# A different order of work in the opening of a layernorm, routed linear and attention kernel

### What is the reference?

```python
xn = layernorm(x)                                  # x: (4, 512, 1024)
q, k, v = xn @ Wq, xn @ Wk, xn @ Wv                # 16 heads of 64, rotary, causal softmax
s = attention(q, k, v) @ Wo
xf = xn.reshape(-1, 1024)
routing = softmax(xf @ gate_w.T)                   # 8 experts
in_scale = routing @ in_channel_scale              # (2048, 1024)
out_scale = routing @ out_channel_scale
out = (xf * in_scale) @ sign(weight).T * out_scale + bias
return x + s * silu(out)
```

### Which lines change?

- Ahead of the router ScalarE makes only the full copies of the four x tiles of round 0. Their high and low parts are made later from `xn_full`: the high parts of tiles 0 and 1 and the low parts of all four on VectorE, the high parts of tiles 2 and 3 on ScalarE. The store of the split norms of round 0 is issued later.
- ScalarE takes the second root of the norm ahead of the first sign and the first table copy.
- The scaled blocks of round 0 go through four buffers: two more lie in a free half of `z`. GpSimd makes all eight low parts, as before.
- The first z tile takes its high matmuls before it waits for the low part.
- In round 0 transposes wait for full copies instead of low parts, the next norms come ahead of the results (`z_scale`), and transposes, gate and input scales of round 1 stand at other places between the z matmuls.
- Warm-up matmuls: 22, 6, 2, 7 and 2 instead of 6, 2 and 4, the first ones ahead of the first transposes.

```diff
-WARM = (6, 2, 4)
+WARM = (22, 6, 2, 7, 2)
...
-        X_BANKS = {1: 1, 2: 0, 3: 1}
+        X_BANKS = {1: 1, 2: 0}
...
+        def xs_buffer(r, k):
+            if r == 0 and k % 4 >= 2:
+                return z[:, 1, (k % 2) * SEQ:(k % 2 + 1) * SEQ]
+            return xs_full[:, k % 2, :]
...
-                sp.wait_ge(x_lo, 8 * (j + 1))
+                if j == 0:
+                    sp.wait_ge(first_lo, QT)
+                else:
+                    sp.wait_ge(x_lo, 8 * j)
...
-                if j < 2:
+                if j == 1:
...
+                if j == 0:
+                    store_xn(j)
...
                     if n == 3:
-                        pe.wait_ge(x_lo, b + 1)
-                    elif n >= QT:
-                        pe.wait_ge(x_lo, 2 * (n - 1) + b + 1)
+                        pe.wait_ge(x_full, b + 1)
+                    elif QT <= n <= 2 * QT:
+                        pe.wait_ge(x_full, 2 * (n - 1) + b + 1)
+                    elif n > 2 * QT:
+                        pe.wait_ge(x_lo, low_count(n - 1, b))
...
-                    pe.wait_ge(x_lo, 2 * tiles_in(r))
+                    pe.wait_ge(x_full, 2 * tiles_in(r))
+                    if r >= 2:
+                        pe.wait_ge(x_lo, low_count(tiles_in(r) - 1, 1))
...
-                    if k == 0 and n < 2:
-                        pe.wait_ge(x_lo, (6, 8)[n])
+                    if k == 0 and n == 1:
+                        pe.wait_ge(x_full, 4)
...
-                    if n == 0:
-                        pe.wait_ge(signed, k + 1)
...
+            def first_part(k, part):
+                for o in range(2):
+                    last = pe.matmul(z_ps[0][:, o, :], part[:, k, 0:P], keep["sign_t"][:, k, o * HALF:(o + 1) * HALF],
+                                     start=(k == 0 and part is xs_hi), stop=(k == KT - 1 and part is xs_lo))
+                return last
+            def first_tile():
+                pe.wait_ge(x_full, 6)
+                for k in range(KT + 1):
+                    if k % 4 == 0 and k < KT:
+                        h = k // 4
+                        if h == 1:
+                            pe.wait_ge(osc_sb, 1)
+                        pe.matmul(osc_ps[:], route_t[:, 0, 0:P], keep["chan_out"][:, h * HALF:(h + 1) * HALF],
+                                  start=True, stop=True).then_inc(osc_mm, 1)
+                    if k < KT:
+                        pe.wait_ge(xs_h, k + 1)
+                        pe.wait_ge(signed, k + 1)
+                        first_part(k, xs_hi)
+                    if k + 3 < KT:
+                        in_scale(0, k + 3)
+                    if k >= 1:
+                        wait_xs_low(pe, 0, k - 1)
+                        last = first_part(k - 1, xs_lo)
+                last.then_inc(z_mm, 1)
             pe.wait_ge(ident_copies, 1)
+            warm(WARM[0])
             x_transposes(0)
             x_transposes(1)
-            warm(WARM[0])
+            pe.wait_ge(gate_in, 16)
+            gate(0, (0, 1))
+            warm(WARM[1])
             x_transposes(2)
             x_transposes(3)
-            pe.wait_ge(gate_in, 16)
-            gate(0, (0, 1))
             gate(0, (2, 3))
-            warm(WARM[1])
+            warm(WARM[2])
             gate_transposes(0)
-            warm(WARM[2])
+            warm(WARM[3])
             route_transposes(0)
+            warm(WARM[4])
             pe.wait_ge(chan_lo, 1)
-            for k in range(4):
+            for k in range(3):
                 in_scale(0, k)
             pe.wait_ge(chan_lo, 2)
-            for k in range(KT):
-                ffn(0, (k,))
-                if k + 4 < KT:
-                    in_scale(0, k + 4)
+            first_tile()
...
-                ffn(QT * j + 1, range(2))
                 if j == 0:
-                    x_transposes(m)
-                    ffn(QT * j + 1, range(2, 4))
-                    x_transposes(m + 1)
-                    ffn(QT * j + 1, range(4, KT))
-                    ffn(QT * j + 2, range(1))
-                    x_transposes(m + 2)
-                    ffn(QT * j + 2, range(1, 4))
-                    x_transposes(m + 3)
-                    ffn(QT * j + 2, range(4, 5))
+                    ffn(1, range(4))
+                    x_transposes(4)
+                    ffn(1, range(4, 7))
+                    x_transposes(5)
+                    ffn(1, range(7, KT))
+                    ffn(2, range(4))
+                    x_transposes(6)
+                    ffn(2, range(4, 5))
+                    x_transposes(7)
+                    ffn(2, range(5, 7))
+                    gate(1)
+                    ffn(2, range(7, KT))
+                    ffn(3, range(2))
+                    gate_transposes(1)
+                    ffn(3, range(2, 5))
+                    route_transposes(1)
+                    ffn(3, range(5, 6))
+                    for k in range(6, KT):
+                        ffn(3, (k,))
+                        in_scale(1, k - 6)
+                    for k in range(2, 4):
+                        in_scale(1, k)
...
+                    if j == 1:
+                        act.wait_ge(first_lo, t + 1)
...
+            def x_copy(n):
+                tok = slice(n * P, (n + 1) * P)
+                for b in range(2):
+                    act.wait_ge(x_tr, 2 * n + b + 1)
+                    act.activation(xn_full[:, 4 * b:4 * b + 4, tok], x_bank(n, b), ACT.Copy).then_inc(x_full, 1)
+            def first_high(n):
+                tok = slice(n * P, (n + 1) * P)
+                act.wait_ge(x_full, 2 * n + 2)
+                act.activation(xn[0][PHI][:, :, tok], xn_full[:, :, tok], ACT.Copy).then_inc(first_hi, 1)
...
             ln_root(0, 2)
+            x_copy(0)
+            x_copy(1)
+            ln_root(1, 2)
             sign(0)
             chan_high(0)
-            x_high(0)
-            ln_root(1, 2)
-            x_high(1)
-            sign(1)
-            x_high(2)
-            x_high(3)
+            x_copy(2)
+            x_copy(3)
             exp_table()
             gate_copy(0)
+            sign(1)
+            route_exp(0)
             chan_high(1)
-            route_exp(0)
+            route_copy(0)
             sign(2)
+            xs_high(0, range(2))
             sign(3)
-            route_copy(0)
-            xs_high(0, range(2))
+            xs_high(0, range(2, 3))
             sign(4)
+            xs_high(0, range(3, 4))
             sign(5)
-            xs_high(0, range(2, 3))
+            xs_high(0, range(4, 5))
             out_scale(0, 0)
-            xs_high(0, range(3, 4))
             sign(6)
-            xs_high(0, range(4, 5))
             sign(7)
             xs_high(0, range(5, KT))
+            out_scale(0, 1)
             ln_root(2, 2)
-            out_scale(0, 1)
-            for j in range(BATCH):
+            first_high(2)
+            first_high(3)
+            out_scale(1, 0)
+            x_high(4)
+            out_scale(1, 1)
+            x_high(5)
+            ln_root(3, 2)
+            out_scale(2, 0)
+            x_high(6)
+            out_scale(2, 1)
+            x_high(7)
+            exp_table()
+            gate_copy(1)
+            out_scale(3, 0)
+            route_exp(1)
+            route_copy(1)
+            out_scale(3, 1)
+            xs_high(1, range(4))
+            ln_root(4, 2)
+            for j in range(1, BATCH):
                 more = j + 1 < BATCH
                 n = QT * j
                 m = n + QT
-                if j >= 1:
...
+                    whole = xn_full[:, ks, tok] if j == 1 else x_bank(n, b)
+                    dve.tensor_tensor(xn[j % 2][PLO][:, ks, tok], whole, raw(xn[j % 2][PHI][:, ks, tok]),
...
+            def first_high(n):
+                tok = slice(n * P, (n + 1) * P)
+                dve.wait_ge(x_full, 2 * n + 2)
+                then(dve.tensor_copy(xn[0][PHI][:, :, tok], xn_full[:, :, tok]))
+            def first_low(n):
+                tok = slice(n * P, (n + 1) * P)
+                if n >= 2:
+                    dve.wait_ge(first_hi, n - 1)
+                dve.tensor_tensor(xn[0][PLO][:, :, tok], xn_full[:, :, tok], raw(xn[0][PHI][:, :, tok]),
+                                  ALU.subtract).then_inc(first_lo, 1)
...
-                    if KT * r + k >= 2:
+                    if r == 0 and k >= 4:
+                        wait_xs_low(dve, 0, k - 4)
+                    elif r >= 1:
                         wait_xs_low(dve, r, k - 2) if k >= 2 else wait_xs_low(dve, r - 1, KT + k - 2)
-                    dve.tensor_tensor(xs_full[:, k % 2, toks],
+                    dve.tensor_tensor(xs_buffer(r, k)[:, toks],
...
-            x_low(1)
-            x_low(0)
-            x_low(2)
-            x_low(3)
             chan_low(0)
+            first_high(0)
+            first_low(0)
+            first_high(1)
             router(0)
             chan_low(1)
             scale(0, range(3))
@@ -624,29 +731,39 @@
             scale(0, range(4, 5))
```

(84 more changed lines are left out.)

### What does the profiler show before the change?

One profiled execution on the slowest core, in us unless ns is written; L12 is line 12 of the kernel. 1 busy time (PEld: TensorE's weight loads), 2 busy tenths in 40 slices (PEclk: granted clock), 3 DMA queues, 4 the chain that ended last, 5 costly groups with the idle time before them and its releaser, 6 DMA issues.

```text
span 1138.5 us, 17762 instructions
## 1 busy us (share of the span) xinstructions
PE 1107.5 (97%) x5620; PEld 925.2 (81%) x5620; DVE 798.3 (70%) x1860; ACT 639.6 (56%) x1344; POOL 385.2 (34%) x240
## 2 busy tenths in 40 slices
PE   4899999999999999999999999999999999999998
PEld 3667777888888888888888888888888887788887
DVE  6768641476767776767776677767677768899865
ACT  6545542366665666646566565666656667645341
POOL 0443646352342433334342352523424335200000
PEclk9899999999999999999999999999999999999999
DMA  9526133220202202021460202202022014586764
GB/s 368 209 93 241 55 94 111 75 65 11 64 9 74 64 10 64 9 64 49 172 221 9 64 18 64 64 9 64 9 74 64 10 64 168 188 282 219 235 212 148
DMA packets 88719, 116.40 MB, mean 102 GB/s; under 512 B 3440, under 2 KB 69104, under 8 KB 87664
## 3 DMA queue, kind: packets, MB, share of 16 engines
q1 hardware_dynamic: 88688, 116.01, 30.4%
HBM read 82.44 MB, written 33.55 MB: 102 GB/s over the span
## 4 chain that ended last, share of the span: by engine, by line
PE 87%; DVE 6%; ACT 3%; issue 1%; POOL 1%; DMA 1%; SPq 0%; DVEq 0%; POOLq 0%; ACTq 0%
PE at_proj L44 17%; PE at_proj L46 17%; PE at_proj L45 17%; PE at_out L1123 7%; PE at_pt L1110 6%; PE ff_z_ps L286 5%; PE at_score L1092 4%; PE at_score L1093 3%; POOL ff_xs_lo L669 1%; PE at_pt L44 1%; PE at_pt L46 1%; PE at_pt L45 1%; PE at_proj L1077 1%; PE at_score L44 1%; PE at_score L45 1%
## 5 line engine op out<-in xcount | busy, mean ns | idle before, releaser
L44 PE MATMUL at_proj<-xn_hi,w_hi 128*128 128x512 f32 x824 | 333.6, 405 | 1.6 <-POOL w_lo L1813 0.8
L46 PE MATMUL at_proj<-xn_hi,w_lo 128*128 128x512 f32 x824 | 322.8, 392 | 0.0
L45 PE MATMUL at_proj<-xn_lo,w_hi 128*128 128x512 f32 x824 | 321.3, 390 | 0.0
L46 PEld LDWEIGHTS at_proj<-xn_hi,w_lo 128*128 128x128 f32 x824 | 154.6, 188 | 34.5
L1797 POOL TENSOR_TENSOR at_turning<-at_turning,rope_table 128x512 f32<-128x512 f32 x64 | 82.8, 1294 | 289.4 <-DVE at_turning L1499 289.4
L44 PEld LDWEIGHTS at_proj<-xn_hi,w_hi 128*128 128x128 f32 x824 | 154.9, 188 | 29.1 <-issue 1.2
L45 PEld LDWEIGHTS at_proj<-xn_lo,w_hi 128*128 128x128 f32 x824 | 155.3, 188 | 27.5
L1297 ACT ACTIVATE at_prob<-at_score,at_neg_max 128x512 f32<-128x512 f32 (+3 forms) x256 | 133.5, 526 | 71.2 <-DVE at_neg_max L1527 70.8
L1805 POOL TENSOR_TENSOR w_lo<-w_stage,w_hi 128x1024 fp32r<-128x1024 f32 x45 | 114.4, 2558 | 162.9 <-ACT w_hi L1259 162.9
L1306 ACT ACTIVATE at_pt_hi<-at_pt 128x512 fp32r<-128x512 f32 (+1 forms) x192 | 94.0, 524 | 99.7 <-PE at_pt L1110 98.9
L1544 DVE TENSOR_TENSOR at_pt_lo<-at_pt,at_pt_hi 128x512 fp32r<-128x512 f32 (+1 forms) x192 | 112.1, 598 | 42.1 <-ACT at_pt_hi L1306 41.1
(11 more groups left out here) (214 smaller groups left out, 1924.9 us busy)
## 6 DMA issues: line engine op xcount, KB each, us to landing
w_stage<-_attn_hidden_states_dram SPq DMA_DIRECT2D x17, 512.0 KB, 6.4
z_store<-z SPq DMA_DIRECT2D x16, 512.0 KB, 2.8
w_stage<-in_L_attn_Wq_dram SPq DMA_DIRECT2D x16, 512.0 KB, 3.8
w_stage<-in_L_attn_Wk_dram SPq DMA_DIRECT2D x16, 512.0 KB, 5.1
w_stage<-in_L_attn_Wv_dram SPq DMA_DIRECT2D x16, 512.0 KB, 6.2
att_store<-at_att_t SPq DMA_DIRECT2D x32, 256.0 KB, 2.0
at_turning<-z_store SPq DMA_DIRECT2D x16, 512.0 KB, 5.4
w_stage<-in_L_attn_Wo_dram SPq DMA_DIRECT2D x12, 512.0 KB, 4.3
```

The lines of the kernel that those rows point to most:

```text
L44: pe.matmul(out, sh, mh, start=first, stop=False, skip_group_check=reopened)
L45: pe.matmul(out, sh, ml, start=False, stop=False, skip_group_check=reopened)
L46: return pe.matmul(out, sl, mh, start=False, stop=final, skip_group_check=reopened)
```

### How long did it take before?

| what | before |
|---|---|
| time, median of 3 runs | 1139.92 us (1139.7 to 1141.13) |
| the profiled execution's own time | 1140.27 us |
| its span | 1138.5 us |
| TensorE busy | 1107.5 us, 97% |
| VectorE busy | 798.3 us, 70% |
| ScalarE busy | 639.6 us, 56% |
| GpSimd busy | 385.2 us, 34% |
| TensorE in the chain that ended last | 87% |

### Did it help?

The kernel now needs 0.76% more time.

The changed kernel takes 1148.69 us (median of 4 runs, 1148.52 to 1149.3) against 1139.81 us before (4 runs). The ratio is 1.0076, 95% interval 1.0059 to 1.0094: slower by 8.9 us. The profiled execution took 1148.59 us, its span is 1146.8 us.

A forecast was written before the change was run, and what follows sets the result against it. The prediction took TensorE, busy for 97% of the span, to bound the kernel, with gains only in the opening. Its terms, 4.6 - 0.5 + 2.0 = 6.1 us off 1139.9, gave 1133.8 us, range 1130.5 to 1138.3.

The forecast's parts named there:

- The router comes about 4.6 us earlier: Way to the router: root about 2.6 us earlier, four x copies fewer on ScalarE 2.0 us; logits some 4.6 us earlier.
- The first result tile gives back 0.5 us: First result tile: ScalarE's six signs and eight high parts remain, so the stretch hardly shortens; 0.5 us given back.
- The rest of round 0 gains 2.0 us: Rest of round 0: with waits for full copies only and earlier norms, about 2 us of TensorE's waits goes.
- Nothing is added to TensorE behind the opening, and attention starts by what is won.: Behind the opening: TensorE gets no added work, so attention starts earlier by the whole gain, 6.1 us.
- The strongest way to the other side: Opening: slow warm-up and VectorE's added copies delay the logits, deferred parts crowd tiles 1 to 3; 1143 us; slower 0.06.

### Why was the prediction wrong?

The main cause of the measured outcome is the new order of VectorE's list at the boundary of rounds 0 and 1. The change moved the low parts of tiles 6 and 7 and the statistics of tiles 8 and 9 between scaled blocks 3 and 4 of round 1, and the finish of that norm behind block 7. With these moved ahead of the blocks, into time in which VectorE idled, and ScalarE's root of that norm with them, the kernel took 1136.85 us instead of 1148.69, 2.7 us less than the kernel before. With only the norm of tiles 8 and 9 moved late in the kernel before (its statistics behind block 3, its finish behind block 7), that one went from 1139.27 to 1146.52 us. What the low parts of tiles 6 and 7 cost by themselves isn't shown: no run moved them alone.

- *The router comes about 4.6 us earlier*, by an earlier root and four x copies fewer ahead of it. Right: the logits' copy went from 24.15 to 19.14 us, 5.0 us.
- *The first result tile gives back 0.5 us.* Nearly right: 0.1 us. Tile 1 starts at 38.85 instead of 43.74 us, 4.9 us earlier; forecast were 4.1.
- *The rest of round 0 gains 2.0 us, from waits for full copies only and from earlier norms.* This step failed in sign: 0.7 us were lost. The waits for low parts did go, but from tile 1 to tile 4 the changed kernel takes 35.74 us where it took 35.04. TensorE waits 1.5 us for an output scale and, at the two input-scale matmuls that stand without other work behind tile 3, 0.56 and 1.15 us.
- *"Nothing is added to TensorE behind the opening, and attention starts by what is won."* This is the step that cost the forecast. Nothing was added to TensorE, but VectorE's list was changed on the way on which TensorE depends for each block. From tile 4 to tile 5 the time went from 9.91 to 23.31 us: 5.8 us of waiting for block 4, 3.0 us for the normalised tile 8, and 4.6 us of slower matmuls. The prediction counted on "earlier norms", and the list of changes, too, says that the next norms come ahead of the results; but the norm of tiles 8 and 9 was cut in two, and its second half stood far later than before: the normalised tile 8 came at 93.8 us, where the old kernel had it at 68.4.
- *The strongest way to the other side*: a warm-up that overruns, and deferred parts that crowd tiles 1 to 3, 1143 us. The warm-up ended at about 9.35 us and delayed nothing. Deferred parts did crowd, but tiles 4 and 5, and at more than the named price, for two reasons that the forecast didn't count.

The first of these is the clock. Its granted value fell from full (2.4 GHz) to 0.50 (1.2 GHz) for the matmuls at 75 to 78 us, behind two short stops of 0.56 and 1.15 us, and at 84 to 88 us, behind the wait of 5.8 us; behind the wait for tile 8 its mean was 0.64 from 94 to 98 us. So stops cost more than their length. Of the 4.6 us that slower matmuls lost, some 1.5 us go to the two short stops, which lie ahead of tile 4 and outside the 8.8 us, and some 3.1 us to the two long ones. This is an estimate from the timelines: the matmuls from the start of tile 4 to its first long stop take 4.03 us (74.59 to 78.62), and the same ones in the kernel before 2.49 (78.78 to 81.27). The Trainium skill, "TensorE: Matmul & The Clock Gate", Part 1, says that a clock gate sets the array to one of these two rates by how busy it has been; the trace agrees, with a granted clock of 0.50 in some stretches and of 1.00 in others.

The second is that VectorE's moved work ran beside GpSimd. The four low parts took 4.3 us (75.34 to 79.66) where they take 2.5 with GpSimd idle (60.79 to 63.28 us in the run with the whole norm early), and five norm operations on 2 columns some 4.6 us (88.31 to 92.94) instead of 0.95 (68.39 to 69.34 in that run). The Trainium skill, "SBUF — State Buffer", section "Who interferes with whom", says that a VectorE instruction with two SBUF inputs contends with a GpSimd instruction that reads SBUF, and that whichever starts second waits for the other's end. By that page, low parts made from the full copy in SBUF instead of from PSUM became open to this; the trace agrees: a low part took up to 1.76 us in the changed kernel, and in the kernel before, from PSUM, at most 0.69 up to 97 us. How much of the 8.9 us this share is worth by itself was not measured: no run kept the late place with GpSimd silent.

Two other suspects are out as the main cause. The first is TensorE's order: two of round 1's first four input-scale matmuls stand bare behind tile 3, with no z matmuls between them. With three of the four spread between z matmuls and nothing else changed the kernel took 1147.17 us, 1.5 us less, which isn't clear of noise. The second is the transfers that the change placed later: they stayed where they are in the run with the whole norm early, which took 1136.85 us. That run was 4.8 us ahead of the kernel before at tile 1 and 2.5 us at tile 5: 1.3 us had gone by tile 4, and 1.0 us went to slow matmuls behind the two bare input-scale matmuls, as tile 4 to 5 took 10.93 us with them and 9.92 when three of the four were spread as well. With the spread that kernel was 1.5 us further at tile 5 but only 0.5 us at tile 8, and its time was 0.4 us less (1136.43 us), which the runs don't tell from nothing.

### What carries over to other kernels?

When a change reorders an engine that isn't the bottleneck, walk its whole list across the boundary to the next stage: for each block that the bottleneck waits for, add up what now stands ahead of it in the queue, and look for the idle time in which that work stood before. Splitting a job such as a norm into an early and a late half makes its result as late as the late half: here tile 8 was normalised at 93.8 us instead of 68.4. A stop of TensorE is priced with the slower matmuls behind it: here some 3.1 us on 8.8 us of long stops, and some 1.5 us on 1.7 us of short ones.

### What was not expected of the hardware?

- Five VectorE operations on 128x2 elements took 0.95 us (68.39 to 69.34) with GpSimd idle and 4.6 us (82.53 to 87.14) beside GpSimd's low parts and bias addition. One of them, a scale and shift of 2 columns, lasted 2.27 us (84.68 to 86.95), beginning 0.10 us behind a GpSimd operation of 2.34 us and ending about with it. The kernel before has such an operation as well, 2.39 us for a product of 2 columns at 92.29 us.
- The contention goes the other way as well. In the changed kernel GpSimd's bias addition that began at 54.45 us took 5.71 us instead of 2.38, while VectorE made five low parts from SBUF (54.28 to 57.90 us). In the run with the low parts of tiles 6 and 7 moved there too, nine in a row (54.34 to 60.37 us), it took 8.12 us. Both times it ended 2.3 us behind the last low part, about its usual length, as if it had been held out by the whole row; no run took this apart.
- Even short stops can bring the clock down: in the run with the whole norm early it fell to 0.50 at 75 us behind two waits of 0.56 and 1.16 us, and with the input-scale matmuls spread it didn't, though one wait of 1.5 us stood there. Each is seen in one trace.
